# Routing weights of layer 0 spread by TensorE in two visits, weight loads issued together, hi products first

### Which function is being tuned?

```python
# x: (8, 512, 128), one batch row per core; ffn0, attn0, ffn0, ffn1, attn1, ffn1
x = x + 0.5 * L0_ffn(layernorm(x)); x = x + L0_attn(layernorm(x)); x = x + 0.5 * L0_ffn(layernorm(x))
x = x + 0.5 * L1_ffn(layernorm(x)); x = x + L1_attn(layernorm(x)); x = x + 0.5 * L1_ffn(layernorm(x))

def L0_ffn(x):                       # H, I, E, K = 128, 64, 32, 8
    aff = sigmoid(x @ Wr + br)
    top_v, top_i = top_k(aff, 8)
    w_full = zeros(T, 32).at[arange(T)[:, None], top_i].set(top_v / (sum(top_v) + 1e-9))
    shared = (silu(x @ Wg_s + bg_s) * (x @ Wu_s + bu_s)) @ Wd_s + bd_s
    gate = silu(einsum("th,ehi->eti", x, Wg) + bg[:, None, :])
    up = einsum("th,ehi->eti", x, Wu) + bu[:, None, :]
    down = einsum("eti,eih->eth", gate * up, Wd) + bd[:, None, :]
    return shared + einsum("te,eth->th", w_full, down)

# L0_attn: 16 heads of 8, causal softmax, output projection
# L1_attn: 16 heads of 8, relu scores divided by their sum, projection, residual, layernorm
# L1_ffn: 8 experts of 512 hidden units, relu, softmax over the masked top-2 scores as weights
```

### Which lines change?

In two of the four layer-0 visits the routing weights no longer go through DRAM, or only partly: in the first visit of stage 0 all four groups, in the first visit of stage 2 the first two. There TensorE multiplies the turned weights (a high and a low part, stacked in 64 rows) by a matrix of ones and zeros that picks the row of each expert, into bank 6, and VectorE multiplies two pairs at once by that bank. GpSimd builds the picking matrix at the start. The loads of layer 0's gate and up weights get buffers of their own, in memory that a later stage uses, and are issued one after another at the start with the down weights, the rows and the attention's loads. The first products of a visit, the logits and the attention's projection do their products on the high part before they wait for the low part; the logits' bias becomes one product, and in three visits the logits go to bank 5. All hooks, the fill order of the attention and the slots of its steps are new.

```diff
+PICK_GROUPS = {0: 4, 2: 2}      # visits gf 0 and 2: groups of 4 pairs of experts spread by TensorE
+PICKS_AT = (4, 7, 2, 1)
+def by_pick(vt, k):
+    return vt.layer == 0 and 1 <= k <= NWB * PICK_GROUPS.get(vt.gf, 0)
 def weighted_slot(vt, k):
+    if by_pick(vt, k):
+        p = (k - 1) // 2
+        return max(2 * p + 3, PICKS_AT[vt.gf] + p)
+    if PICK_GROUPS.get(vt.gf, 0):
+        return k + 1
     return max(k + 1, WEIGHTS_AT[vt.c] + (k - 1) // 2)
...
 PLACES = {
     "start": (
-        ("ln", 0, 0, 0, 5, 3, 0, 9, 11),
-        ("cut", 0, "dve", 8, 8, 4),
-        ("cut", 1, "dve", 4, 12, 9),
+        ("ln", 0, 0, 1, 3, 1, 2, 6, 1),
     ),
     "ffn0 0 0": (
-        ("route", 0, 0, 0, 0, 0, 0, 0, 0, 0, 0, 0),
-        ("cut", 2, "pool", 0, 0, 1),
...
-        ("ln", 0, 1, 1, 0, 1, 4, 2, 4),
-        ("route", 0, 1, 9, 10, 10, 8, 3, 13, 13, 6, 7),
+        ("route", 0, 0, 0, 0, 0, 9, 2, 0, 1, 1, 6, 12),
+        ("cut", 0, "dve", 0, 0, 0),
+        ("cut", 1, "dve", 0, 0, 1),
...
+        ("ln", 0, 1, 0, 0, 1, 3, 2, 2),
+        ("route", 0, 1, 4, 6, 6, 0, 4, 8, 8, 10, 4, 13),
...
     "ffn0 2 0": (
-        ("ln", 2, 1, 9, 0, 10, 12, 12, 11),
-        ("route", 2, 1, 13, 14, 14, 15, 21, 26, 30, 45, 45),
-        ("load", 12, "sp", 5),
+        ("route", 2, 1, 15, 15, 15, 24, 22, 24, 25, 28, 28, 46),
+        ("load", 12, "sp", 0),
+        ("ln", 2, 1, 7, 0, 8, 11, 11, 13),
...
+        with ExitStack() as first:
+            sb("before_k_one0", [P, 2 * NBA * P], F32, first)
+            early = sb("early", [P, NLOADS0, LOAD * P], F32, first)
...
         def products(eng, o, w_hi_, w_lo_, v_hi, v_lo, start=True, stop=True, lo_ready=None, **kw):
             eng.matmul(o, w_hi_, v_hi, start=start, stop=False, **kw)
+            if lo_ready:
+                eng.matmul(o, w_lo_, v_hi, start=False, stop=False, **kw)
+                eng.wait_ge(*lo_ready)
+                return eng.matmul(o, w_hi_, v_lo, start=False, stop=stop, **kw)
...
         def pe_logits(eng, vt):
...
+            o = bank[at_][:, 0:TH * ne].rearrange("p (t e) -> p t e", t=TH)
+            eng.matmul(o, ones[:, :], br[:, vt.layer, 0:ne].unsqueeze(1).broadcast_to([1, TH, ne]), start=True, stop=False, skip_group_check=True)
+            eng.wait_ge(xnT_hi_ready, vt.G + 1)
             for t in range(TH):
-                o, ts = bank7[:, t * vt.ne:(t + 1) * vt.ne], slice(t * P, (t + 1) * P)
-                eng.matmul(o, ones[:, :], br[:, vt.layer, 0:vt.ne], start=True, stop=False)
-                ins = products(eng, o, xnT_hi[:, vt.c, ts], xnT_lo[:, vt.c, ts], w_hi_[:, 0:vt.ne], w_lo_[:, 0:vt.ne], start=False)
+                ts = slice(t * P, (t + 1) * P)
+                for w_ in (w_hi_, w_lo_):
+                    eng.matmul(o[:, t, :], xnT_hi[:, vt.c, ts], w_[:, 0:ne], start=False, stop=False, skip_group_check=True)
+            eng.wait_ge(xnT_lo_ready, vt.G + 1)
+            for t in range(TH):
+                ins = eng.matmul(o[:, t, :], xnT_lo[:, vt.c, t * P:(t + 1) * P], w_hi_[:, 0:ne], start=False, stop=True, skip_group_check=True)
...
+        def pe_pick(eng, vt, k):
+            eng.wait_ge(picks_ready, k // NWB + 1)
+            eng.wait_ge(pick_lo_ready, pick_visit(vt) + 1)
+            wait_bank(eng, PICK_BANK)
+            for i in range(2):
+                e = 2 * (k - 1 + i)
+                one_of = picks[:, e:e + 2, :].rearrange("p e i -> p (e i)")
+                ins = eng.matmul(bank[PICK_BANK][:, cols(i)], one_of, w_rows[:, :], start=(i == 0), stop=True, skip_group_check=True)
+            ins.then_inc(picked, 1)
+            read_when(hid_ready, vt.v * NU0 + k + 2, PICK_BANK)
...
         def act_wT_out(eng, vt):
             eng.wait_ge(wT_ps, vt.gf + 1)
+            if vt.gf in PICK_GROUPS:
+                done = pick_use(vt, 1)
+                if done:
+                    eng.wait_ge(picked, done)
+                eng.activation(w_rows[:, :], bank7[0:2 * E0, 0:HALF], ACT.Copy).then_inc(pick_hi_ready, 1)
...
+        def dve_pick_lo(eng, vt):
+            if vt.gf in PICK_GROUPS:
+                lo = slice(E0, 2 * E0)
+                eng.wait_ge(pick_hi_ready, pick_visit(vt) + 1)
+                eng.tensor_tensor(w_rows[lo, :], bank7[lo, 0:HALF], w_rows[lo, :].bitcast(F32), ALU.subtract).then_inc(pick_lo_ready, 1)
+
+        def dve_picked(eng, vt, k):
+            m = vt.v * NP + k - 1
+            eng.wait_ge(prod_ready, m + 2)
+            eng.wait_ge(picked, pick_use(vt, k) + 1)
+            wait_hidden(eng, vt, k + 1)
+            at, to = m % NPROD, hid_use(vt, k) % NHID
+            eng.tensor_tensor(hid[:, to:to + 2, :].rearrange("p i s -> p (i s)"), prod[:, at:at + 2, :].rearrange("p i s -> p (i s)"),
+                              bank[PICK_BANK][:, :], ALU.mult).then_inc(hid_ready, 2)
...
+        def sp_early(eng, n):
+            src, _, _, m = loads[n]
             if n < NLOADS0:
-                dst = dst.rearrange("p (u t b) -> p u t b", t=2, b=P)
-            eng.dma_start(dst, src).then_inc(w_in[n % 4], 16)
+                dst = early[:, n, 0:m * P].rearrange("p (u t b) -> p u t b", t=2, b=P)
+            else:
+                dst = stage[:, n % 4, 0:m * P]
+                if n == NLOADS0:
+                    eng.wait_ge(const_ready, 4)
+            eng.dma_start(dst, src).then_inc(early_in[n], 16)
...
         def sp_spread(eng, vt, g):
-            n = groups_before(vt.gf) + g
+            if (vt.gf, g) not in GROUP_OF:
+                return
+            n = GROUP_OF[vt.gf, g]
...
         @block.sync
...
-            eng.wait_ge(const_ready, 2)
-            sp_load(eng, 3)
+            sp_early(eng, 3)
+            sp_early(eng, 4)
+            sp_raw(eng, 1)
...
+            sp_early(eng, 8)
+            sp_raw(eng, 3)
+            sp_raw(eng, 4)
             eng.dma_start(row[:, :, :], rows).then_inc(row_in, 16)
+            for n in range(NLOADS0, W1_FIRST):
+                sp_early(eng, n)
```

More of the change, by code:

```diff
@@ L234 @@
+        ("cut", 2, "pool", 2, 4, 4),
+        ("ln", 0, 1, 0, 0, 1, 3, 2, 2),
+        ("spread", 0, 0, 13, 9),
+        ("cut", 8, "pool", 6, 5, 11),
+        ("cut", 6, "pool", 8, 17, 9),
+        ("route", 0, 1, 4, 6, 6, 0, 4, 8, 8, 10, 4, 13),
     ),
     "ffn0 0 1": (
[L236 to L239, removed]
@@ L240 @@
-        ("cut", 10, "pool", 10, 29, 20),
-        ("cut", 11, "dve", 9, 15, 23),
-        ("spread", 0, 1, 17, 20),
+        ("qkv", 1, 0, 18, 10, 10, 10, 12, 12, 11, 15, 13, 13, 13, 13, 13, 13, 15, 15, 15, 17, 23, 30, 37, 47, 42),
+        ("tail0", 0, 0, 0, 0, 0, 0, 1, 1),
+        ("cut", 9, "pool", 8, 14, 5),
+        ("cut", 11, "dve", 3, 9, 10),
+        ("spread", 0, 1, 19, 25),
+        ("ln", 1, 0, 1, 1, 6, 8, 9, 8),
+        ("cut", 10, "pool", 1, 28, 15),
     ),
     "ffn0 2 0": (
-        ("end0", 1, 1, 4, 4, 6, 6, 8, 9),
@@ L246 @@
[L246 to L248 removed]
+        ("route", 2, 1, 15, 15, 15, 24, 22, 24, 25, 28, 28, 46),
+        ("cut", 13, "dve", 10, 10, 12),
+        ("load", 15, "sp", 3),
         ("load", 13, "sp", 6),
[L250 to L260, removed]
+        ("load", 12, "sp", 0),
+        ("ln", 2, 1, 7, 0, 8, 11, 11, 13),
+        ("end0", 1, 1, 2, 1, 6, 4, 6, 6),
+        ("cut", 14, "pool", 10, 2, 12),
+        ("cut", 12, "dve", 7, 8, 7),
+        ("cut", 15, "pool", 9, 0, 10),
+        ("cut", 16, "pool", 12, 4, 14),
+        ("cut", 19, "pool", 13, 12, 25),
@@ L261 @@
+        ("cut", 17, "pool", 14, 19, 24),
+        ("load", 14, "sp", 6),
+        ("cut", 18, "dve", 14, 13, 22),
+        ("spread", 2, 0, 4, 13),
     ),
     "ffn0 2 1": (
-        ("tail0", 2, 0, 1, 1, 2, 1, 2, 1),
-        ("ln", 3, 0, 2, 4, 2, 6, 6, 7),
-        ("route", 3, 0, 9, 9, 9, 11, 11, 15, 16, 20, 26),
+        ("tail0", 2, 0, 0, 1, 2, 2, 3, 1),
         ("cut", 20, "pool", 0, 0, 0),
-        ("cut", 21, "pool", 0, 1, 3),
-        ("cut", 22, "pool", 3, 4, 2),
-        ("cut", 23, "pool", 0, 0, 0),
@@ L270 @@
[L270 to L275, removed]
+        ("cut", 23, "pool", 1, 1, 12),
+        ("cut", 21, "pool", 0, 0, 0),
+        ("route", 3, 0, 11, 11, 11, 13, 15, 24, 25, 22, 31, 37),
+        ("cut", 25, "pool", 26, 28, 36),
+        ("cut", 24, "pool", 9, 12, 17),
+        ("spread", 2, 1, 8, 8),
@@ L336, in schedule @@
+NEGATE_AT = (2, 5, 10, 13, 19, 25, 33, 42)
+TURN_AT = (3, 6, 10, 16, 21, 30, 36, 43)
+ROWS_AT = (3, 6, 11, 15, 21, 29, 35, 42)
+PV0_AT = (8, 14, 20, 25, 29, 32, 37, 38, 42, 48, 57, 57)
+TAKE0_AT = (25, 39, 57)
+PV1_AT = (5, 6, 10, 10, 12, 15, 16, 18, 20, 22, 25, 27, 28, 31, 46, 46)
+TAKE1_AT = (17, 50)
 def schedule():
     order = []
-    zeroing = [("pool", "zero", (piece,)) for piece in range(6)]
+    zeroing = [("pool", "picks", (piece,)) for piece in range(4)] + [("pool", "zero", (piece,)) for piece in range(6)]
@@ L348, in block @@
                 hooks += [(slots[0], "act", "cut_hi", (n,)), (slots[1], lo_by, "cut_lo", (n,))]
```

(39 more changed lines are left out.)

236 lines of the change are left out of this document (130 added, 106 removed).

### What does the profiler show before the change?

One profiled execution on the slowest core, in us unless ns is written; L12 is line 12 of the kernel. 1 busy time (PEld: TensorE's weight loads), 2 busy tenths in 40 slices (PEclk: granted clock), 3 DMA queues, 4 the chain that ended last, 5 costly groups with the idle time before them and its releaser, 6 DMA issues.

```text
span 359.5 us, 7601 instructions; the slowest of 8 cores (356.9 to 359.5 us)
## 1 busy us (share of the span) xinstructions
PE 314.5 (87%) x2482; PEld 271.0 (75%) x2482; DVE 248.5 (69%) x616; ACT 219.0 (61%) x420; POOL 96.7 (27%) x120
## 2 busy tenths in 40 slices
PE   0679899978999879879887999999899999998995
PEld 0569788767666558768777998999867667997994
DVE  2355877877997425486688679878764758877773
ACT  3344545628355624155626789789878576866882
POOL 1521202004221120042512246542430030624323
PEclk9999999999999977996998999999999999999999
DMA  6465463000000103646592330120000001201200
GB/s 144 143 183 155 107 155 108 11 0 2 1 2 2 47 1 86 142 142 178 135 248 64 102 97 2 57 63 2 0 2 2 3 3 30 90 2 58 78 2 15
DMA packets 21591, 23.91 MB, mean 67 GB/s; under 512 B 3858, under 2 KB 17586, under 8 KB 21554
## 3 DMA queue, kind: packets, MB, share of 16 engines
q1 hardware_dynamic: 21554, 23.43, 24.1%
HBM read 22.47 MB, written 0.95 MB: 65 GB/s over the span
## 4 chain that ended last, share of the span: by engine, by line
PE 59%; DVE 16%; issue 7%; ACT 7%; DMA 6%; POOL 3%; SPq 2%; POOLq 0%; DVEq 0%; ACTq 0%
PE pair L587 8%; PE pair L589 7%; PE pair L588 7%; PE pair L715 7%; PE pair L882 4%; PE bank L898 4%; PE bank L587 3%; DMA stage<-in_w 3%; PE bank L867 3%; PE bank L589 2%; PE bank L588 2%; PE pair L815 2%; PE pair L846 2%; DVE h_lo L1185 2%; PE bank L694 2%
## 5 line engine op out<-in xcount | busy, mean ns | idle before, releaser
L587 PE MATMUL pair<-xnT_hi,w_hi 128*128 128x256 f32 x216 | 75.2, 348 | 1.4 <-DVE hs L1194 1.2
L588 PE MATMUL pair<-xnT_lo,w_hi 128*128 128x256 f32 x216 | 63.2, 293 | 0.0
L589 PE MATMUL pair<-xnT_hi,w_lo 128*128 128x256 f32 x216 | 63.0, 292 | 0.0
L1185 DVE TENSOR_TENSOR h_lo<-hid,h_hi 128x512 fp32r<-128x512 f32 x56 | 44.1, 793 | 14.2 <-ACT h_hi L1003 13.6
L999 ACT ACTIVATE hid<-pair,bias 128x256 f32<-128x256 f32 x104 | 47.3, 473 | 8.7 <-PE pair L589 7.5
L995 ACT ACTIVATE gate<-pair,bias 128x256 f32<-128x256 f32 x64 | 29.4, 472 | 32.1 <-PE pair L589 25.8
L715 PE MATMUL pair<-hid,w_down 128*128 128x256 f32 x128 | 40.7, 406 | 8.7 <-DVE hid L1179 8.7
L587 PEld LDWEIGHTS pair<-xnT_hi,w_hi 128*128 128x128 f32 x216 | 43.7, 203 | 3.8 <-DVE hs L1194 1.5
L588 PEld LDWEIGHTS pair<-xnT_lo,w_hi 128*128 128x128 f32 x216 | 43.8, 203 | 1.4
L589 PEld LDWEIGHTS pair<-xnT_hi,w_lo 128*128 128x128 f32 x216 | 43.5, 201 | 0.0
L587 PE MATMUL pair<-h_hi,w_hi 128*128 128x256 f32 x128 | 37.0, 289 | 1.0 <-DVE h_lo L1185 1.0
(11 more groups left out here) (190 smaller groups left out, 734.7 us busy)
## 6 DMA issues: line engine op xcount, KB each, us to landing
wb<-weights SPq DMA_DIRECT2D x32, 256.0 KB, 4.6
stage<-in_w SPq DMA_DIRECT2D x24, 256.0 KB, 5.0
wb<-weights SPq DMA_DIRECT2D x8, 512.0 KB, 4.1
w_down<-in_w SPq DMA_DIRECT2D x4, 256.0 KB, 7.5
stage<-in_wa SPq DMA_DIRECT2D x4, 256.0 KB, 4.9
heads<-aT SPq DMA_DIRECT2D x2, 256.0 KB, 3.2
x<-in_x SPq DMA_DIRECT2D x2, 128.0 KB, 3.4
row<-in_rows SPq DMA_DIRECT2D x1, 256.0 KB, 6.0
```

The lines of the kernel that those rows point to most:

```text
L587: eng.matmul(o, w_hi_, v_hi, start=start, stop=False, **kw)
L588: eng.matmul(o, w_hi_, v_lo, start=False, stop=False, **kw)
L589: return eng.matmul(o, w_lo_, v_hi, start=False, stop=stop, **kw)
L1185: return eng.tensor_tensor(two(h_lo, m), hidden_pair(vt, p), two(h_hi, m).bitcast(F32), ALU.subtract)
```

### What were the times without the change?

| what | value |
| --- | --- |
| time, median of 3 runs | 364.3 us (363.89 to 371.42) |
| time of the profiled execution | 361.25 us |
| its span on the slowest core (6) | 359.5 us |
| spans of the eight cores | 356.9 to 359.5 us |
| busy: TensorE, VectorE, ScalarE, GpSimd | 87%, 69%, 61%, 27% |
| chain that ended last | TensorE 59%, VectorE 16%, issue 7%, ScalarE 7%, DMA 6% |
| TensorE busy in 0 to 10, 10 to 20, 20 to 30 us | 0.66, 6.47, 8.60 us |
| TensorE busy and granted clock, 130 to 145 us | 13.30 us, 0.67 |
| TensorE busy and granted clock, 165 to 200 us | 30.59 us, 0.87 |

### What happened to the run time?

The kernel now needs 3.6% less time.

The kernel took 350.97 us (median of 4 runs, 348.82 to 352.02) against 364.5 us before (median of 4): 0.9638 of it, 95% interval 0.9589 to 0.9687, about 13 us faster. One of the four runs before, 371.42 us, fell in a state in which the cores of one die show a lower granted clock, and such runs are left out of every ratio. The profiled execution took 350.23 us, 11 us less than the profiled one before; the spans of the eight cores are 344.2 to 348.5 us, and the mean granted TensorE clock is 0.985 to 0.992 (0.964 to 0.976 before).

What follows compares the result with a forecast made beforehand. TensorE (87% busy) was taken to bound most of the span; 2.5 + 3 + 1.5 + 2 + 2 us removed less 3.2 us added gave 7.8 us, from 364.3 to 356.5 us, range 349 to 363.5 us.

Steps and rivals of the forecast that it cites:

- the sum: Whole kernel: removed 2.5 + 3 + 1.5 + 2 + 2 us, added 3.2 us, so 7.8 us faster.
- The routing chain at the start: First norm: with no weight cut ahead, xnT_lo ready near 7.5 us, not 10.0, moving the routing chain forward about 2.5 us.
- Two short stalls and one of 1.6 us gone: Start of layer 0: loads under way and second norm hooked elsewhere remove most of these stalls, say 3 us.
- the faster pitch earlier: Start of layer 0: steadier TensorE work brings the 0.12 us product pitch, instead of 0.21 us, earlier; say 1.5 us.
- Spreads on chip in the second layer-0 stage: TensorE waits 7.1 us for hid there; spreading two groups on chip spares the DRAM trip, say 2 us.
- Hi products first: Products on hi halves ahead of lo save perhaps 0.2 us in each of twelve visits, 2 us.
- Picks cost 2.9 us of TensorE: Added on the bounding engine: 24 picking products of 256 columns at 0.12 us, 2.9 us.
- The way to the other side: Early loads share DMA engines, picks wait for one bank, TensorE falls to 0.21 us: 368 us; slower by over 2% 0.07.

### Why was the prediction right, and where its sum was off?

The forecast was 356.5 us, 349 to 363.5, faster; the kernel went from 364.5 to 350.97 us. Direction and range held; the gain was 13 us where the sum said 7.8.

Below, a visit's end is the moment at which VectorE updates x for that half of the tokens, as the median of the eight cores; the last such update came at 356.0 us before and at 343.5 us after.

**The main cause** is that two parts of the change meet: TensorE spreads the routing weights, and the order of instructions counts on it. With early loads and hi products first in all of them, the four combinations gave the last update of x at

| | weights through DRAM | weights spread by TensorE |
| --- | --- | --- |
| old order | 357.5 us | 363.9 us |
| new order | 360.8 us | 343.5 us |

against 356.0 us in the kernel before. Either part alone lost, 6.4 and 3.3 us; both together gained 14.0 us. In device time, the changed kernel with the weights through DRAM again took 366.25 us, 1.2% more than the kernel before beside it, and with the old order 371.92 us, 2.7% more.

What went away is not a wait that the kernel before had. Its VectorE never stood ahead of a multiplication by the routing weights in the first 60 us, and 2.1 us in all on the slowest core. In the new order with the weights through DRAM it stood there 4.3 to 8.5 us in the first 60 us, and the heads of the attention's second half came back late behind the spreads; TensorE then waited 8.1 and 13.5 us for hid (the expert values after that multiplication) in the two layer-0 stages. So spreading on chip is what lets the new order pay. The other way round, a visit with picks (the products that spread the weights) has two banks for its up products instead of three, so VectorE must come to them in time, and in the old order it does not: TensorE waited 3.7 us for it in the first visit. Whether another order would do as well with the weights through DRAM was not tried.

**The routing chain at the start, 2.5 us earlier by an xnT_lo at 7.5 us.** It ended at 7.7 us, the weights came 3.5 us earlier (11.24 against 14.73 us), and the logits' single bias product and hi-first order, which the sum left out here, account for 0.7 us of the first visit: with the logits made as before it took 44.7 instead of 44.0 us. Right in mechanism, a little small.

**Two short stalls and one of 1.6 us gone, 3 us, and the faster pitch earlier, 1.5 us, less 16 picks.** Together with the chain that is about 5 us for the first two visits; they gave 5.8 us, and by the measured price of the picks (below, 5 us for these 16) the rest gave about 11. But the reason given, that all loads are under way, was not the one that counts. Early loads in the old order and without picks made the first visit 1.0 us longer (48.6 against 47.6 us). With loads at the old pace in the new order, and nothing waiting in their queue for routing weights, it was as short as after on three cores (43.8 to 44.6 us) and 3 to 4 us longer on the other five (on four of them the granted clock fell between 20 and 30 us), so that the last update came 2.5 us later. The second visit was 26.1 to 26.4 us in every run with the old order and 23.8 to 23.9 us in every run with the new one, whatever the loads and picks: 2.2 us of the 5.8 are order alone. Part of that is only where the marks lie, since 13 fewer TensorE instructions stand between them (158 against 171 on every core).

**Spreads on chip in the second layer-0 stage, 2 us, less 1 us of picks.** This is the step that was mis-sized: the stretch between the attention's projections and visits 2.0 and 2.1 gave 7.2 us. The forecast counted only the waits for hid, 7.1 us, and took 2 us of them for the trip through DRAM. Those waits fell by more than it said, from 7.2 to 2.0 us on the median core between 120 and 200 us, though VectorE had stood idle ahead of its multiplications for only about 2 us in the whole kernel before. It put the clock of this stage at nothing: 8.5 us were not granted before from the first projection to the end of visit 2.1, and 3.4 us after. And it overlooked that the second half's projection stands in the same stretch and waits for a transfer of its own: the heads' write, whose mix could be issued 4.5 us after it before and 2.1 us after it in the changed kernel. With the six groups spread through DRAM as well, unread, that became 5.8 us again and the stretch 2.3 us longer. The logits' form gave 0.7 us there (24.9 against 24.2 us). Visit 2.1 gave 3.0 us, and it was 28.7 to 29.7 us in all runs with the old order and 26.3 to 27.5 us in those with the new one, so that is order. How the 7.2 us divide over hid, clock and mix was not parted, as they overlap.

**Hi products first, 0.2 us in each of twelve visits, 2 us.** With the waits for the low part put back first, the last update came 2.3 us later. The size was right (twelve times 0.2 is 2.4 us, though the sum took 2), the place was not: nothing in the first two visits, 1.4 us in the stretch that holds layer 1's attention. By the ratio to the kernel before (0.983 against 0.964) it is some 7 us; 2.9 us of that is the kernel before itself, which took 361.4 us beside this run and 364.3 us beside the changed kernel, and 2 us is that the slowest core and the profiled execution stand differently to their medians. The runs with unread spreads and with old logits compare with the same drift.

**Picks cost 2.9 us of TensorE.** This term is the one that failed by most. The forecast took the 0.12 us of the expert products; a pair of picks takes 0.63 us out of TensorE's stream, 7.5 us for the twelve pairs. The old order bears it out: there, with early loads, putting the picks in made the last update 6.4 us later. The two down products beside them start 0.21 us apart too at the same clock, so the picks go at about the pace of those; why is open. That TensorE's busy time still fell, from 314.5 to 312.4 us, goes with a pitch of 0.12 us that began 7.2 us earlier and a mean granted clock of the slowest core that rose from 0.970 to 0.989.

**Luck in the sum.** Two errors of opposite sign met. What was removed is about 20 us (12.5 us at the last update and 7.5 us for picks) where the forecast had 11, and what was added is 7.8 us where it had 3.2. With the picks at their measured price and nothing else changed, the sum would have been 3.2 us, or 361.1 us: still inside the range, but not faster by over 2%.

**The way to the other side.** It was to be 368 us, by early loads that crowd each other, picks that wait for one bank, and a TensorE that falls back to the slow pitch. The late landing is real (the load that ended last in the chain of the changed kernel took 6.9 us, 4.15 us before), and with the old order the picks and early loads did end there, at 371.92 us. The new order is what kept it away. What the order is worth with neither picks nor early loads was not tried.

### What carries over to other kernels?

When a change takes transfers away, look at what else stands behind them in the same queue, not only at who waits for their data: here the write of another stage landed in 2.1 us instead of 4.5. Before calling a transfer's trip a cost, look whether the engine that reads it ever stood idle for it: here it did for 2.1 us of 360. Price an added product from a row of its own kind and its neighbours: 0.63 us for a pair, not 0.24. A mechanism and the order of instructions have to be priced together; each half of this change, alone, lost time, so a trial of one half would have rejected it. A wait in a queue of issues holds back all that stands behind it: a wait of 10.5 us for routing weights made weight loads late that had nothing to do with them.

### What did the runs show of the hardware that was not expected?

The same program, in the same execution, was granted different clocks on different cores: with each weight load issued only after an earlier one had been cut, four cores had less than full speed from 20 to 30 us (0.70 and 0.62 on core 6) and were 3 to 4 us slower in a visit of 44 us than three cores at 1.00. How busy TensorE was before does not tell them apart: from 10 to 20 us it was busy for 7.47 us on core 3, whose clock fell, and for 6.93 us on core 2, whose clock did not. And at the start of both kernels the products go at 0.21 us although the profile shows a granted clock of 1.00; they change to 0.12 us at 20.9 us after the change and at 28.0 us before it.
